# One-hot rows weighted on ScalarE and four feature buffers in a sparse graph-attention kernel

**Trace summary.** One profiled execution on the slowest core, in us unless ns is written; L12 is line 12 of the kernel. 1 busy time (PEld: TensorE's weight loads), 2 busy tenths in 40 slices (PEclk: granted clock), 3 DMA queues, 4 the chain that ended last, 5 costly groups with the idle time before them and its releaser, 6 DMA issues.

```text
span 2383.4 us, 40383 instructions
## 1 busy us (share of the span) xinstructions
PE 1691.4 (71%) x12234; PEld 1395.4 (59%) x12234; DVE 1664.3 (70%) x7055; ACT 956.2 (40%) x1277; POOL 1378.9 (58%) x1420
## 2 busy tenths in 40 slices
PE   4666777777866538888884866664888884776665
PEld 3334454444545538777783756654787773675665
DVE  2568888888898635888773554444787874687776
ACT  4567777777773013333331211111333321333232
POOL 2023533424434476777727777777677775677773
PEclk9778787788786555666655555555555555555555
DMA  9999999999993121222202222222122221122111
GB/s 329 318 381 418 404 400 406 398 408 407 401 406 133 20 34 24 35 32 34 33 17 34 36 35 35 33 34 34 29 36 32 35 34 29 25 35 33 34 32 22
DMA packets 133795, 337.00 MB, mean 141 GB/s; under 512 B 76749, under 2 KB 78797, under 8 KB 100782
## 3 DMA queue, kind: packets, MB, share of 16 engines
q1 hardware_dynamic: 89774, 286.41, 31.9%
q0 software_dynamic: 43840, 48.49, 13.0%
HBM read 321.38 MB, written 13.40 MB: 140 GB/s over the span
## 4 chain that ended last, share of the span: by engine, by line
DMA 28%; PE 21%; POOL 17%; issue 16%; DVE 11%; ACT 5%; SPq 1%; DVEq 1%; ACTq 0%; POOLq 0%
DMA adjq<-adj 24%; PE ps L801 12%; POOL arena L574 12%; POOL adjq L574 5%; DMA arena<-table,arena 4%; PE ps L646 3%; ACT arena L1021 2%; PE ps L864 2%; PE ps L783 2%; DVE arena L1548 1%; ACT arena L1009 1%; PE ps L661 1%; ACT arena L1032 1%; SPq L477 1%; DVE arena L1601 1%
## 5 line engine op out<-in xcount | busy, mean ns | idle before, releaser
L574 POOL DMA_INDIRECT arena<-table,arena x1226 | 1221.8, 997 | 845.0 <-issue 406.9
L801 PE MATMUL ps<-arena 128*128 128x66 f32 x3652 | 732.1, 396 | 171.6 <-DVE arena L1601 91.5
L801 PEld LDWEIGHTS ps<-arena 128*128 128x128 f32 x3652 | 720.8, 308 | 182.2 <-issue 142.8
L1009 ACT ACTIVATE arena<-adjq 128x2048 bf16<-128x2048 int32 x256 | 489.0, 1910 | 207.5 <-DMA adjq<-adj 206.0
L1032 ACT ACTIVATE arena<-arena 128x1408 f32<-128x1408 bf16 (+3 forms) x128 | 187.5, 1466 | 594.0 <-DVE arena L1515 335.3
L1515 DVE TENSOR_SCALAR arena<-arena 128x128 bf16<-128x128 bf16 x1520 | 368.3, 277 | 0.6 <-issue 0.4
L744 PE MATMUL ps<-arena 128*128 128x512 bf16 (+2 forms) x1792 | 325.0, 353 | 0.0
L744 PEld LDWEIGHTS ps<-arena 128*128 128x128 bf16 x1792 | 146.7, 117 | 181.7 <-issue 128.3
L1021 ACT ACTIVATE arena<-ps 128x512 bf16<-128x512 f32 (+2 forms) x300 | 156.2, 572 | 196.2 <-PE ps L864 196.1
L574 POOL DMA_INDIRECT adjq<-table,arena x144 | 139.4, 968 | 125.1 <-DMA table<-tab 82.4
L783 PE MATMUL ps<-arena 128*128 128x48 bf16 x1504 | 69.9, 212 | 195.0 <-DVE arena L1548 195.0
(11 more groups left out here) (192 smaller groups left out, 2001.5 us busy)
## 6 DMA issues: line engine op xcount, KB each, us to landing
adjq<-adj SPq DMA_DIRECT2D x256, 1024.0 KB, 8.8
arena<-table,arena POOLq DMA_INDIRECT x1226
table<-tab SPq DMA_DIRECT2D x80, 138.0 KB, 3.3
adjq<-table,arena POOLq DMA_INDIRECT x144
arena<-x_turned SPq DMA_DIRECT2D x1, 2048.0 KB, 14.9
result<-nodes SPq DMA_DIRECT2D x16, 128.0 KB, 2.0
w<-weights SPq DMA_DIRECT2D x1, 346.8 KB
nodes<-x SPq DMA_DIRECT2D x1, 0.2 KB, 23.1
```

Source lines behind the costliest of these rows:

```text
L574: pool.indirect_dma_start(feat_of(l, g, b)[:, e, :], None, rows, bass.IndirectOffsetOnAxis(ap=idx[:, at:at + 1], axis=0)).then_inc(gathere ...
L801: mm = pe.matmul(ps[:, 6, k * TC:(k + 1) * TC], row(j), edges(e), start=first, stop=last)
L1009: act.activation(ab[:, b, r * QC:(r + 1) * QC], adjq[:, r, :], ACT.Copy, accum_out=rs[:, bass.ds(t, 1), r]).then_inc(converted, 1)
```

**Old kernel.**

- median of 3 runs: 2384.74 us (2381.99 to 2388.21)
- the profiled execution's own time, its span: 2385.37 us, 2383.4 us
- mean granted TensorE clock, of full speed: 0.622
- busy: TensorE, VectorE, ScalarE, GpSimd: 71%, 70%, 40%, 58%
- the sums (L801, all layers): 732.1 us busy in 3652 matmuls, 396 ns each
- the gathers into arena (L574, all layers): 1221.8 us busy in 1226, 997 ns each
- the casts of the one-hot rows (L1032): 187.5 us busy in 128, 1466 ns each
- first gather of layers 1, 2, 3, 4: at 833.57, 1250.95, 1600.99, 1982.51 us

**Task.**

```python
def _gat_layer(h, adj_mask, W_l, lw, lb, a):          # l = 0, 1
    Wh = h @ W_l
    e = leaky_relu(u + v.T + c, negative_slope=0.2)   # u, v: one score per node
    att = softmax(where(adj_mask, e, NEG_INF), axis=1)
    return elu(att @ Wh)
...
a = (adj == 1); x1 = a @ x / sum(a, axis=1)           # l = 2
...
e = leaky_relu((wh @ a_src)[:, None] + (wh @ a_dst)[None, :], 0.01)
out = softmax(where(edge_index > 0, e, NEG_INF), axis=1) @ wh + bias      # l = 3
...
h_prime = softmax(where(adj > 0, e, NEG_INF), axis=1) @ Wh; elu(h_prime)  # l = 4
```

**Modification.** In layers 1, 3 and 4 ScalarE no longer casts the one-hot rows in two wide pieces; after the exponential it makes 23 (29) activations of 128 x 128 that cast and multiply by the softmax weights, one per pair, with a scale for each partition. The sums read the gathered rows themselves; `fs` and VectorE's product are gone there (layer 0 keeps them). The cast of layer 2 is made in four pieces, one per tile, and TensorE waits for the rows tile by tile. The body groups have four feature buffers in place of two, the two new ones in space of `adjq`; a gather waits for the sums of the group four before. The hunks left out pass the number of the buffer, and split `scaled` for layer 0.

```diff
@@ -231,6 +231,8 @@
         feat = take(2 * NE * TW).rearrange("p (a e c) -> p a e c", a=2, c=TW)
         head_feat = adjq[:, :, :].rearrange("p r j -> p (r j)").bitcast(F32)[:, 0:2 * NE * TW].rearrange(
             "p (a e c) -> p a e c", a=2, c=TW)
+        more_feat = adjq[:, :, :].rearrange("p r j -> p (r j)").bitcast(F32)[
+            :, 2 * NE * TW:2 * (NE + BODY.chunks) * TW].rearrange("p (a e c) -> p a e c", a=2, c=TW)
         rest = HEAD.npair - IN_MAIN
         unused = hid[:, NT // 2:, :].rearrange("p t c -> p (t c)")
         rest_rows = unused[:, 0:rest * P]
...
@@ -248,7 +250,6 @@
         mb = take(HEAD.npair * P, BF16)
         st = take(2 * HEAD.npair * P, BF16).rearrange("p (a e i) -> p a e i", a=2, i=P)
         stf = take(HEAD.npair * P).rearrange("p (e i) -> p e i", i=P)
-        fs = take(NE * TC).rearrange("p (e c) -> p e c", c=TC)
         assert Place.at <= build_end, (Place.at, build_end)
         Place.at = lists_end
         iotab = take(P, BF16)
...
@@ -394,12 +395,12 @@
         def pipelined(eng, turn_of, lag):
 
             for g in range(4):
-                turn_of(g, g // 2, g % 2)
-            with eng.Fori(2, NGR // 2 - 1) as i:
-                for b in range(2):
-                    turn_of(2 * i + b, i, b)
-            for g in range(NGR - 2, NGR + lag):
-                turn_of(g, g // 2, g % 2)
+                turn_of(g, g // 2, g % 4)
+            with eng.Fori(1, NGR // 4 - 1) as i:
+                for f in range(4):
+                    turn_of(4 * i + f, 2 * i + f // 2, f)
+            for g in range(NGR - 4, NGR + lag):
+                turn_of(g, g // 2, g % 4)
 
 
         FILLED = 15 + 2 * UT + 1
...
@@ -436,8 +437,13 @@
 
             return i * (16 * BODY.chunks) + (l * BUFFER_CHUNKS + HEAD.chunks) * 16
 
-        def feat_of(l, g, b):
-            return (head_feat if l > 0 and form_of(g) is HEAD else feat)[:, b, 0:form_of(g).chunks, :]
+        def feat_of(l, g, f):
+
+            if l == 0:
+                return feat[:, f % 2, 0:form_of(g).chunks, :]
+            if form_of(g) is HEAD:
+                return head_feat[:, f, :, :]
+            return feat[:, f, 0:BODY.chunks, :] if f < 2 else more_feat[:, f - 2, :, :]
 
         def own_row(g, j, main, others):
             return others[:, j - IN_MAIN, :] if form_of(g) is HEAD and j >= IN_MAIN else main[:, j, :]
...
@@ -571,17 +577,22 @@
                 rows = tables[l % 2] if l == 0 or chunks.stop > EARLY else tables[l % 2][0:OLD_ROWS, :]
                 for e in chunks:
                     at = chunks_before(g) + e
-                    pool.indirect_dma_start(feat_of(l, g, b)[:, e, :], None, rows,
+                    pool.indirect_dma_start(feat_of(l, g, g % 4)[:, e, :], None, rows,
                                             bass.IndirectOffsetOnAxis(ap=idx[:, at:at + 1], axis=0)).then_inc(gathered[b], 16)
 
             def buffer_free(l, g):
 
                 pool.wait_ge(gathered[g % 2], (l * BUFFER_CHUNKS + (g // 2) * BODY.chunks + 1) * 16)
-                used_in, user = (l, g - 2) if l == 0 or g - 2 >= HEADS else (l - 1, g + NGR - 4)
-                if SLOPE[used_in] is None:
+                if l == 0 or g >= HEADS + 4:
+                    used_in, user = l, g - (2 if l == 0 else 4)
+                elif l == 1:
+                    used_in, user = 0, NGR - 2 + g % 2
+                else:
+                    used_in, user = l - 1, g - 4 + (NGR if g < 4 + HEADS else 0)
+                if used_in == 0:
+                    pool.wait_ge(fs_ready, user + 1)
+                else:
                     pool.wait_ge(sum_mm, used_in * NGR + user + 1)
-                else:
-                    pool.wait_ge(fs_ready, gats_before(used_in) * NGR + user + 1)
                 pool.sem_inc(waited_pool, 1)
 
 
...
@@ -795,9 +806,11 @@
                                        start=(k == tiles[0]), stop=(k == tiles[-1]))
                 mm.then_inc(um_mm, 1)
 
-            def sums(form, row, edges):
+            def sums(form, row, edges, tile_ready=None):
 
                 for j, k, e, first, last in form.in_tiles():
+                    if first and tile_ready is not None:
+                        tile_ready(k)
                     mm = pe.matmul(ps[:, 6, k * TC:(k + 1) * TC], row(j), edges(e), start=first, stop=last)
                     if k == UT // 2 - 1 and last:
                         mm.then_inc(half_sum_mm, 1)
...
@@ -886,15 +900,14 @@
                     if l < NL - 1 and has(g - 2):
                         product(AFTER[l][0], g - 2, b, Sparse)
                     if has(g):
-                        pe.wait_ge(stf_ready, g * 2 + ((l - 1) * NGR + 1) * 2)
-                        if gat:
-                            pe.wait_ge(fs_ready, gn)
-                        else:
+                        if not gat:
                             pe.wait_ge(gathered[b], all_gathered(l, i))
-                        if not gat and has(g - 1):
-                            pe.wait_ge(sum_used, g + sum(k < l for k in range(NL) if k not in ELUS) * NGR)
-                        sums(form_of(g), lambda j: stf[:, j, :],
-                             lambda e: fs[:, e, :] if gat else feat_of(l, g, b)[:, e, 0:TC])
+                            if has(g - 1):
+                                pe.wait_ge(sum_used, g + sum(k < l for k in range(NL) if k not in ELUS) * NGR)
+
+                        def tile_ready(k):
+                            pe.wait_ge(stf_ready, g * UT + ((l - 1) * NGR * UT + k + 1))
+                        sums(form_of(g), lambda j: stf[:, j, :], lambda e: feat_of(l, g, f)[:, e, 0:TC], tile_ready)
                 pipelined(pe, turn_of, PE_LAG[l])
 
             build_and_first_layer()
...
@@ -1023,15 +1036,24 @@
 
                 def rows_in_float32(g, b, half):
 
-                    first = form_of(g).first_of_tile(UT // 2)
-                    es = slice(first, form_of(g).npair) if half else slice(0, first)
                     act.wait_ge(st_ready, g + (l * NGR + 1))
-                    if not (l == 1 and isinstance(g, int) and g == 0):
-
-                        act.wait_ge(sum_mm if half else half_sum_mm, g + l * NGR)
-                    act.activation(stf[:, es, :], st[:, b, es, :], ACT.Copy).then_inc(stf_ready, 1)
-
-                def turn_of(g, i, b):
+                    act.wait_ge(sum_mm if half else half_sum_mm, g + l * NGR)
+                    for k in (2 * half, 2 * half + 1):
+                        first = form_of(g).first_of_tile(k)
+                        es = slice(first, form_of(g).first_of_tile(k + 1) if k < UT - 1 else form_of(g).npair)
+                        act.activation(stf[:, es, :], st[:, b, es, :], ACT.Copy).then_inc(stf_ready, 1)
+
+                def weighted_rows(g, b):
+
+                    act.wait_ge(sum_mm, g + l * NGR)
+                    act.wait_ge(edge_exp, g + (gats_before(l) * NGR + 1))
+                    for j, k, e, first, last in form_of(g).in_tiles():
+                        o = act.activation(stf[:, j, :], st[:, b, j, :], ACT.Copy, scale=we[:, e:e + 1])
+                        if last:
+                            o.then_inc(stf_ready, 1)
+
+                def turn_of(g, i, f):
+                    b = f % 2
                     if l == 1 and has(g - 3):
                         put(3, g - 3, 1 - b, Sparse)
                     if l < NL - 1 and has(g - 2):
...
@@ -1042,17 +1064,19 @@
                         copy_rows(g)
                     if l < NL - 1 and has(g - 2):
                         take_turned(AFTER[l][0], g - 2, b, Sparse)
-                    if has(g):
+                    if not gat and has(g):
                         rows_in_float32(g, b, 1)
                     if gat and has(g):
                         self_exp_of(l, g)
                         edge_exp_of(l, g)
+                        weighted_rows(g, b)
                     if l in ELUS and has(g - 1):
                         elu_exp_of(l, g - 1, Sparse)
-                    if has(g + 1):
+                    if not gat and has(g + 1):
                         rows_in_float32(g + 1, 1 - b, 0)
 
-                rows_in_float32(0, 0, 0)
+                if not gat:
+                    rows_in_float32(0, 0, 0)
                 pipelined(act, turn_of, ACT_LAG[l])
 
             def build_and_first_layer():
...
@@ -1508,7 +1532,7 @@
             def rows_free(l, g):
 
                 if not (l == 1 and isinstance(g, int) and g < 2):
-                    dve.wait_ge(stf_ready, g * 2 + ((l - 1) * NGR - 1) * 2)
+                    dve.wait_ge(stf_ready, g * UT + ((l - 1) * NGR - 1) * UT)
 
             def row_of_edges(g, b, e):
 
...
@@ -1580,27 +1604,30 @@
                 slink(dve.tensor_tensor(zs, zs, mrow, ALU.subtract))
                 dve.tensor_scalar(ws, zs, 0.0, None, ALU.min).then_inc(self_in, 1)
 
-            def edge_inputs(l, g, b):
+            def edge_inputs(l, g, f):
 
                 c = form_of(g).chunks
```

(30 more changed lines are left out.)

**Effect.** About level: a run takes 0.41% less time than it did.

The changed kernel takes 2373.68 us (median of 8 runs, 2369.0 to 2374.49) against 2382.88 us of the kernel before timed beside it: ratio 0.9959, 95% interval 0.9949 to 0.9969. That is 9.2 us faster; 28 us had been forecast. Two large effects of opposite sign lie in this small difference.

| layer | before | changed | difference |
|---|---|---|---|
| 1 | 417.4 | 395.9 | -21.5 |
| 2 | 350.0 | 347.4 | -2.6 |
| 3 | 381.5 | 367.4 | -14.1 |
| 4 | 400.9 | 428.2 | +27.3 |

What follows compares the result with a forecast made beforehand. GpSimd's gathers were taken to set the pace in layers 1 to 4, with TensorE becoming layer 1's limit. Gains of 8 + 10.8 + 9.1 = 28 us off 2384.7 gave 2357 us, range 2342 to 2377.

Steps and rivals of the forecast that it cites:

- 8 us in layer 1: Layer 1: of 20 us freed on GpSimd, 8 us counted as gain, because TensorE becomes the limit.
- 10.8 in layer 3: Layer 3: TensorE needs about 20 us a turn, less than 17 gathers, so GpSimd's whole 10.8 us wait comes back.
- 9.1 in layer 4: Layer 4: GpSimd's 9.1 us wait at the fifth group comes back, as in layer 3.
- the price of a row: ScalarE: one weighted row of 128 put at 0.18 us, 4 us for all 23.
- strongest way to slower: Layer 4: rows cost 0.4 us, ELU's exponential comes 9.2 us later, VectorE stalls, turns take 25.8 us; end near 2402 us.
- the sums would start about as before: TensorE's sums: the first five rows, 0.9 us, are ready sooner than the product was, so the start hardly moves.
- GpSimd's waits for buffers: Layers 1, 3, 4: waits of 10.65, 10.78 and 9.08 us at the fifth group go with four buffers.
- The three shorter waits of layer 1: GpSimd in layer 1: waits for feature buffers, together 9.5 us, that four buffers remove.
- almost full: TensorE in layer 1: 22.8 us a turn with 0.30 us of waiting, so it becomes the limit.
- counted as nothing: VectorE sheds the 1.34 us product per turn, ScalarE two wide casts (2.85 us); neither is a term of the 28 us.

**Why the forecast was right in sign and wrong in size.**

The forecast was 2357 us, 28 us off, as the sum of 8 us in layer 1, 10.8 in layer 3 and 9.1 in layer 4; the time is 2373.7 us, inside the range of 2342 to 2377 us and at a third of the gain. That it fell inside the range is in part luck: a gain of 47 us, larger than forecast, and a loss of 38 us met there. The main cause: in layer 4 the 23 weighted rows were put ahead of the ELU's exponential in ScalarE's queue, and VectorE waits for that exponential early in its turn. VectorE's idle time ahead of its use went from 0.5 to 106.0 us over the layer. With that exponential alone moved ahead of the rows, in layer 4 alone, it is 1.3 us, and the kernel takes 2332.1 us, 47 us less than before instead of 9.

**Layer 4 was forecast to gain 9.1 us, and lost 27.3.** The step that failed is the price of a row. It was put at 0.18 us, 4 us for 23, by the 0.12 us between two small exponentials and 0.96 ns an element of the wide cast. These two figures don't give 0.18 us: the 0.12 us is that of 17 elements, and 111 more at 0.96 ns make it 0.23 us. The trace of the changed kernel has 6.83 us for 23, a start every 0.29 us.

What a row would do to the turn can be worked out from the trace of before: 8.6 us from the scores' product to the edges' exponential, then the rows and 0.5 us for the ELU's exponential, then 7.2 us of VectorE's work behind it, 16.3 us plus the rows. With 4 us that makes 20.3 us, with 6.8 us 23.1 us. Where the ELU's exponential stood ahead of the rows, the turns of the layer took 20.8 us on average over the last 13 intervals, so by this sum 4 us would have been hidden and 6.8 us were not: the changed kernel's turns took 23.3 us (21.9 before), with VectorE idle 6.6 us in each. Rows of 4.69 us, the plain casts of the next paragraph, bear the sum out: 21.0 us by it, 21.3 us measured.

The forecast named this mechanism as its strongest way to slower and worked it at 0.4 us a row, 25.8 us a turn; the mechanism was right, and the price of a row, 0.29 us, lay between its two figures. That the sums would start about as before was right: in the turns shown, 10.8 us behind the start of the scores' product, 10.3 us before. The same exponential stands behind the rows in layer 1 too, and VectorE waits 10.3 us for it there; what moving it there would bring was not run.

**Why a row costs 0.29 us.** With the same activations as plain casts, without the scale from a column (which leaves the weights out of the sums), a row took 294 ns and started every 0.20 us, so the estimate of 0.18 us was near a cast and not this instruction: the column costs 92 ns a row, and 2.1 us a turn. The Trainium skill, "ScalarE: Activation LUTs", section "What ACT_TABLE_LOAD costs", says that an activation with immediate scale and bias takes 186 ns + 0.833 ns an element, that each [128,1] pointer operand adds about 93 ns, and that neighbours overlap by about 93 ns. By that, as an estimate, a plain row of 128 is 293 ns and a weighted one 386 ns, starting every 0.29 us; this case's traces agree, with 294 and 386 ns. Both instructions that the forecast had leant on were of other kinds: a 17-wide one and a wide cast.

**GpSimd's waits for buffers go: right for the long ones.** The 10.65, 10.78 and 9.08 us waits at the fifth group are gone from the trace. With the four buffers and their loop alone the kernel took 2344.8 us, 34.6 us less than before; with the gain of the loop alone taken off (9.4 us, below), the buffers are worth about 25 us, near to the 28 forecast for the whole. Layer 3 gained 14.1 us for 10.8 forecast. By layers, four buffers gave 4.7, 3.7, 10.2 and 9.6 us in layers 1 to 4 beyond the loop alone, where 8, 0, 10.8 and 9.1 had been forecast. The three shorter waits of layer 1, 9.5 us, were put down to buffers too, and that was wrong: with the loop of four alone and two buffers they were gone as well. They stand 13 to 14 us behind idle times of VectorE, told next.

**Layer 1 was forecast to gain 8 us and gained 21.5.** Two steps failed. TensorE was called almost full, and the coming limit, from one turn of 22.8 us with 0.30 us of waiting. The table by stretch shows this turn and the next of the kernel before; after the length come the busy us of PE, PEld, DVE, ACT and POOL, then the granted clock, the DMA share and GB/s.

```profile
1011.40:1034.10 22.70, 22.00 (x147) 20.08 (x147) 18.50 (x87) 8.30 (x15) 17.52 (x18) 0.50 0.23 35
1034.20:1058.50 24.30, 19.02 (x147) 17.30 (x147) 18.71 (x87) 8.30 (x15) 18.65 (x19) 0.64 0.23 33
```

The same 147 matmuls took 22.00 us where the clock was 0.50 (the level of 1.2 GHz), and 19.02 us where it was 0.64 on average, with the higher level for a part. A turn wholly at the lower clock had been taken for all. In the next one TensorE waited 1.29 us for VectorE ahead of the sums and 3.39 us at the turn's end:

```profile
1058.59 1.10 PE L783 MATMUL ps<-arena 128*128 128x48 bf16 x23 [3.39 <-DVE arena L1548]
```

So TensorE was not what set the pace: over the last 13 intervals the turns of layer 1 took 23.3 us before and 21.0 us in the changed kernel, below the 22.8 us that were called almost full. And the 24.3 us turns held about 3 us of idle time that no wait explains, four times in the layer, each in the first turn after the loop jumps back:

```profile
1010.32 1.01 DVE L1548 TENSOR_TENSOR arena<-arena 128x816 bf16<-128x816 bf16 x1 [3.02 <-issue]
...
1057.52 1.01 DVE L1548 TENSOR_TENSOR arena<-arena 128x816 bf16<-128x816 bf16 x1 [2.87 <-issue]
...
1103.97 1.01 DVE L1548 TENSOR_TENSOR arena<-arena 128x816 bf16<-128x816 bf16 x1 [2.90 <-issue]
...
1150.65 1.01 DVE L1548 TENSOR_TENSOR arena<-arena 128x816 bf16<-128x816 bf16 x1 [3.15 <-issue]
```

The four buffers brought a loop with four turns in its body, which jumps back once. The forecast did not count that. With this loop alone the kernel took 2375.2 us, 9.4 us less than before (ratio 0.9955, 0.9938 to 0.9972), and layer 1 407.8 us for 417.4. So of layer 1's 21.5 us the loop gave 9.6, the buffers 4.7, and the rest of the change 7.2.

**The product on VectorE and the wide casts are shed: counted as nothing, worth 12.7 us.** That is the distance between four buffers alone (2344.8 us) and the whole change with the exponential moved (2332.1 us). How much of it is the product and how much the other casts and waits was not taken apart. The move needs the buffers: with two buffers the weighted rows made the kernel 61 us slower than before (2440.8 us). Of that, 28.4 us lie in layer 4, where the ELU's exponential stood behind the rows there too; layers 1 and 3 were 11.8 and 19.3 us slower, since a buffer is then held until the sums end.

So, with the numbers that were measured: loop 9.4, buffers about 25, work shed 12.7, together 47 us gained; the ELU's exponential behind the rows gave 38 us of it back (47.3 - 9.2, each against the kernel before timed beside it; layer 4 alone says 41.7 us).

What makes the 3 us at a jump back stays open: the runs show that it falls on the first turn after one, and that it goes when the jump goes. The traces hold a hint. In each of the four idle times above, a transfer on the DMA queue that the profile calls "instruction" (q14) starts 0.4 to 1.3 us into it, and three such transfers lie within 6 us around it, while only two lie in the 42 us between the first two. That fits code being loaded after the jump; no run separates it from other causes.

**What to carry to other kernels.**

When work moves to an engine with much idle time, read what stands behind it in that engine's queue and who waits for it, and price the instruction in its own form, a scale from a column included, since here 6.8 us of such rows a turn in place of 4.7 us cost one layer 31.8 us. A buffer that is read later in the turn has to be paid for with more buffers, or the move costs more than it saves. And read several turns before calling one typical: the clock and the jump back of a loop made neighbours differ by 2 to 3 us.

**What the hardware showed that was not expected.**

- A scale read from a [128,1] column makes a 128 x 128 activation from bf16 to float32 386 ns instead of 294 ns, and 23 of them 6.83 us instead of 4.69 us.
- A loop's jump back left VectorE idle for 2.9 to 3.2 us, without a wait in the profile, where VectorE was the limit (layer 1). In layers 3 and 4 of the same kernel, where VectorE waited for gathered rows ahead of the scores, the trace shows no such gap. With four buffers alone, where the rows had been gathered in time, it does, once in each of these layers, behind the one jump:

```profile
1791.05 1.01 DVE L1562 TENSOR_TENSOR arena<-arena 128x816 bf16<-128x816 bf16 x1 [3.12 <-issue]
...
2160.59 1.01 DVE L1562 TENSOR_TENSOR arena<-arena 128x816 bf16<-128x816 bf16 x1 [3.82 <-issue]
```
